# Maxima transposed between the score pairs, exponentials 11 steps behind the maxima, weighings 2 behind them

**Trace summary.** How to read it: one execution, slowest core, us unless ns; L and a number is a source line. 1 busy time by engine, 2 the same in 40 slices (tenths; PEclk the granted TensorE clock), 3 DMA queues, 4 the chain that set the end, 5 groups by cost and what they waited for, 6 DMA issues and landing times.

```text
span 290.4 us, 4278 instructions
## 1 busy us (share of the span) xinstructions
PE 271.2 (93%) x1579; PEld 129.0 (44%) x1579; DVE 197.8 (68%) x227; ACT 174.9 (60%) x212; POOL 160.1 (55%) x145
## 2 busy tenths in 40 slices
PE   8999988989899999999999999999999788899964
PEld 7447552334344444455444544454445223353422
DVE  6488775676776777876776688866776877764221
ACT  3333465666667676766477676765676766657830
POOL 3950989999999999963000699800000999400000
PEclk9999997999999999999999999999999999999997
DMA  6848294692739042991179034951196001011002
GB/s 211 262 152 242 86 201 156 109 145 87 245 74 143 3 163 75 161 251 53 63 128 161 6 144 89 142 172 38 41 167 122 0 3 37 1 38 37 0 0 74
DMA packets 16020, 31.11 MB, mean 107 GB/s; under 512 B 2232, under 2 KB 8248, under 8 KB 14656
## 3 DMA queue, kind: packets, MB, share of 16 engines
q1 hardware_dynamic: 15168, 30.15, 44.4%
q10 hardware_dynamic: 832, 0.69, 0.8%
HBM read 20.21 MB, written 10.49 MB: 106 GB/s over the span
## 4 chain that ended last, share of the span: by engine, by line
PE 70%; DVE 17%; issue 4%; DMA 3%; ACT 2%; SPq 1%; ACTq 0%; POOL 0%; DVEq 0%; POOLq 0%
PE o_ps L1030 16%; PE job_ps L807 13%; DVE maxima L673 13%; PE pair_ps L1002 13%; PE pair_ps L1015 10%; PE job_ps L920 4%; DMA stack<-qk_scratch 3%; DVE qk_lo L689 2%; PE job_ps L819 2%; PE pair_ps L895 2%; PE pair_ps L807 2%; PE pair_ps L1037 2%; PE o_ps L819 1%; PE job_ps L879 1%; PE job_ps L862 1%
## 5 line engine op out<-in xcount | busy, mean ns | idle before, releaser
L673 DVE TENSOR_REDUCE maxima<-pair_ps 128x2 f32<-128x1024 f32 x128 | 155.6, 1222 | 57.9 <-PE pair_ps L1002 57.6
L528 ACT ACTIVATE probs<-pair_ps 128x1024 f32<-128x1024 f32 x128 | 130.9, 1024 | 61.4 <-PE pair_ps L1015 60.6
L1030 PE MATMUL o_ps<-probs,vals 128*32 128x512 f32 x512 | 69.0, 611 | 0.1
L1015 PE MATMUL pair_ps<-stack 49*128 49x512 f32 x256 | 57.3, 443 | 8.6 <-DVE maxima L673 7.5
L1002 PE MATMUL pair_ps<-stack 48*128 48x512 f32 x256 | 63.9, 493 | 0.7 <-DMA stack<-qk_scratch 0.5
L402 POOL TENSOR_TENSOR vals<-v_new,row 128x256 f32<-128x256 f32 x16 | 11.3, 732 | 77.3 <-ACT v_new L558 77.0
L1002 PEld LDWEIGHTS pair_ps<-stack 48*128 48x128 f32 x256 | 24.1, 184 | 48.9 <-issue 39.0
L1015 PEld LDWEIGHTS pair_ps<-stack 49*128 49x128 f32 x256 | 24.3, 185 | 27.6 <-DVE maxima L673 19.6
L501 POOL TENSOR_TENSOR prod<-amap,x_tok 128x1024 f32<-128x1024 f32 x12 | 28.5, 2379 | 0.9
L503 POOL TENSOR_TENSOR y<-y,prod 128x1024 f32<-128x1024 f32 x8 | 19.0, 2377 | 0.6
L1030 PEld LDWEIGHTS o_ps<-probs,vals 128*32 128x32 f32 x512 | 10.1, 108 | 20.1 <-issue 18.3
(11 more groups left out here) (143 smaller groups left out, 295.4 us busy)
## 6 DMA issues: line engine op xcount, KB each, us to landing
stack<-qk_scratch SPq DMA_DIRECT2D x42, 256.0 KB, 6.8
qk_scratch<-qk_hi SPq DMA_DIRECT2D x16, 256.0 KB, 4.0
qk_scratch<-qk_lo SPq DMA_DIRECT2D x16, 256.0 KB, 4.1
x_tok<-x SPq DMA_DIRECT2D x4, 512.0 KB, 10.7
out<-y SPq DMA_DIRECT2D x8, 256.0 KB, 2.1
x_raw<-xT SPq DMA_DIRECT2D x3, 512.0 KB, 5.7
fa_now<-fa_rows SPq DMA_DIRECT2D x4, 256.0 KB, 6.5
stack<-qk_scratch SPq DMA_DIRECT2D x6, 128.0 KB, 3.4
```

The source lines that it names most:

```text
L528: nc.scalar.activation(probs[:, t % 4, :, :], ps[:, :, :], ACT.Exp, scale=SCALE).then_inc(exp_done, 1)
L673: nc.vector.tensor_reduce(maxima[:, gg % 2, :, pair, i], pair_ps[SLOT["S", u]][:, :, :], AX_X, ALU.max, negate=True).then_inc(s_reduced, 1)
L1015: ins = nc.tensor.matmul(pair_ps[SLOT["T", t]][:, a, :], stack[64 * a:64 * a + ROWS + 1, 1, p, j * P:(j + 1) * P], stack[64 * a:64 * a + R ...
L1030: ins = nc.tensor.matmul(o_ps[h * VW:(h + 1) * VW, :], vals[:, j, gg % G * HG + h, :], probs[:, (2 * k + h // 2) % 4, h % 2, :], start=(j ...
```

**Old kernel.**

| | before |
|---|---|
| time, median of 2 runs | 295.23 us (294.34 to 296.13) |
| the profiled execution: time, span | 292.16 us, 290.4 us |
| PE busy | 271.2 us (93%) |
| DVE busy | 197.8 us (68%) |
| ACT busy | 174.9 us (60%) |
| PE share of the chain that ended last | 70% |
| DVE share of that chain | 17% |
| maximum over a pair of scores (L673), mean | 1222 ns, 128 of them |
| exponential (L528), mean | 1024 ns, 128 of them |
| granted TensorE clock, last of 40 slices | 0.7 |

**Computes.**

```python
# B, S, E, H, CD = 4, 512, 256, 16, 64; HD = 16; fi = 0.3 * 0.7; everything float32
qkv = (x @ Wqkv.T + bqkv).reshape(B, S, 3, H, HD).transpose(2, 0, 3, 1, 4)
q, k, v = qkv[0], qkv[1], qkv[2]
attn = softmax(einsum('bhid,bhjd->bhij', q, k) / sqrt(HD), axis=-1)
coh = sigmoid(tanh(concat([x, cs]) @ Wc1.T + bc1) @ Wc2.T + bc2).transpose(0, 2, 1)
mod = attn * coh[..., None]
mod = mod / (mod.sum(-1, keepdims=True) + 1e-08)
fp = layernorm(relu(cs @ We1.T + be1) @ We2.T + be2, ln_g, ln_b)
fa = softmax(einsum('be,se->bs', fp, pe), axis=-1)
mod = (1.0 - fi) * mod + fi * fa[:, None, :, None]
x = x + einsum('bhij,bhjd->bhid', mod, v).transpose(0, 2, 1, 3).reshape(B, S, E) @ Wout.T + bout
# then x = x + (two quaternion products and a gate, which act on each token's 256 features as one fixed map)
```

**Patch.** The table lets exponentials follow 11 instead of 12 steps behind the maxima, and weighings 2 instead of 3 behind those. The jobs max stand between S and T of an even step, one step earlier, on TensorE and on ScalarE; before they came after everything else of an odd step. Other jobs move to other steps. The ring of exponentials has six entries. To find room for it, three smaller tiles share memory with others. After the last tok and back jobs TensorE multiplies ones (4 and 3 matmuls of 128x128), whose result nothing reads. One wait ahead of the loads of the stack is for 2 * half - 2 loads of maxima in place of the larger of that and half.

```diff
@@ -27,9 +27,9 @@
 
 PER_BATCH = G * IT * 2
 STEPS = B * PER_BATCH
-LEAD = 12
-
-LAG = 3
+LEAD = 11
+
+LAG = 2
 
 
 
@@ -39,18 +39,20 @@
 HALF_SLOTS = 3
 
 
-JOB_STEPS = {"max0": 9, "max1": 17, "max2": 25, "max3": 33, "coh0": 2, "coh1": 6, "z": 7, "v1": 10, "zt": 11,
-             "q0": -20, "k0": -18, "q1": -14, "k1": -10, "v0": -6, "field": 27,
-             "tok0": 24, "tok1": 32, "tok2": 40, "tok3": 48, "back0": 36, "back1": 52, "out0": 60, "out1": 62}
+JOB_STEPS = {"max0": 8, "max1": 16, "max2": 24, "max3": 32, "coh0": -10, "coh1": 14, "z": 15, "zt": 17,
+             "v0": -2, "v1": 6, "q0": -22, "k0": -20, "q1": -14, "k1": 2, "field": 23,
+             "tok0": 24, "tok1": 32, "tok2": 40, "tok3": 48, "back0": 36, "back1": 52, "out0": 58, "out1": 60}
 FIRST_STEPS = {"k0": 0, "dq1": 1, "dk1": 2, "q1": 3, "k1": 4, "v0": 5, "v1": 6, "cond": 7, "norms": 7, "coh0": 8,
-               "max0": 9, "fpre": 9, "coh1": 10, "z": 11, "zt": 12, "fpair": 16, "flog": 20}
-SECOND_STEPS = {"q0": -19, "k0": -18}
-LAST_STEPS = {"back0": 34, "tok3": 46, "back1": 47, "out0": 48, "out1": 49}
+               "max0": 9, "fpre": 9, "coh1": 10, "z": 11, "zt": 12, "fpair": 18, "flog": 20, "field": 29}
+SECOND_STEPS = {"q0": -18, "k0": -16, "k1": -10, "coh0": -4}
+LAST_STEPS = {"tok0": 22, "tok1": 30, "back0": 32, "tok2": 38, "tok3": 44, "back1": 45, "out0": 46, "out1": 47}
 BEFORE = ["dq0", "dk0", "q0"]
 
 EARLY = 15
 
-FORE_STEPS = (PER_BATCH * (B - 1) + 38, PER_BATCH * (B - 1) + 42)
+FORE_STEPS = (PER_BATCH * (B - 1) + 34, PER_BATCH * (B - 1) + 36)
+
+BETWEEN = ("max0", "max1", "max2", "max3")
 
 LATE = ("q0", "q1", "k0", "k1", "out0", "out1")
 
@@ -65,10 +67,20 @@
             if b == 0 and name in BEFORE:
                 continue
             table.setdefault(PER_BATCH * b + step, []).append((name, b))
-    return table
+    return {step: sorted(jobs, key=lambda job: job[0] not in BETWEEN) for step, jobs in table.items()}
 
 
 JOBS = jobs_by_step()
+
+
+def between(n):
+    return [job for job in JOBS.get(n, []) if job[0] in BETWEEN]
+
+
+def others(n):
+    return [job for job in JOBS.get(n, []) if job[0] not in BETWEEN]
+
+
 LAST_STEP = max(JOBS)
 ORDER = [(name, 0) for name in BEFORE] + [job for n in range(LAST_STEP + 1) for job in JOBS.get(n, [])]
 PLACE = {job: n for n, job in enumerate(ORDER)}
@@ -101,8 +113,7 @@
 
 
 def bank_number(job):
-
-    return PLACE[job] % 4 if PLACE[job] < EARLY else 1 if job == ("q0", 1) else 0
+    return PLACE[job] % 4 if PLACE[job] < EARLY else 0
 
 
 def before_in_bank(job):
@@ -172,7 +182,9 @@
         coh = sb("coh", [P, 2, IT, H])
         maxima = sb("maxima", [P, 2, 2, 2, IT])
         max_rows = sb("max_rows", [16, P], F32R)
-        probs = sb("probs", [P, 4, 2, S])
+        probs = sb("probs", [P, 6, 2, S])
+
+        dir_part = probs[:, 5].bitcast(F32R)
         v_new = sb("v_new", [P, IT, E])
         v_sum = sb("v_sum", [P, 2, E])
         bv4 = sb("bv4", [P, E])
@@ -200,11 +212,12 @@
         fld = sb("fld", [B, 3, E])
         fbn = sb("fbn", [B, 6])
         fstat = sb("fstat", [B, 8])
-        fexp = sb("fexp", [B, S])
+        fexp = w_dir[0:B, 1, :]
         fpair = sb("fpair", [B, P])
         fpairT = sb("fpairT", [P, B])
         fvec = sb("fvec", [P, KT])
-        fa_now = sb("fa_now", [P, S])
+
+        fa_now = w_dir[:, 0, :]
 
 
         pair_ps = [ctx.enter_context(nc.psum_tensor(f"pair_ps{i}", [P, 2, S], F32)) for i in range(3)]
@@ -307,7 +320,7 @@
                 for side in range(2):
                     sp.wait_ge(side_written[side], 32 * (half + 1))
 
-                wait(sp, max_loaded, 16 * max(2 * half - 2, half))
+                wait(sp, max_loaded, 16 * (2 * half - 2))
 
                 wait(sp, t_filled, 16 * (half - HALF_SLOTS + 1))
                 first = 2 if half == 0 else 0
@@ -523,9 +536,9 @@
                 act.wait_ge(t_filled, t + 1)
                 if t % 2 == 0:
 
-                    wait(act, av_done, t // 2 - 1)
+                    wait(act, av_done, t // 2 - 2)
                 ps = pair_ps[SLOT["T", t]]
-                nc.scalar.activation(probs[:, t % 4, :, :], ps[:, :, :], ACT.Exp, scale=SCALE).then_inc(exp_done, 1)
+                nc.scalar.activation(probs[:, t % 6, :, :], ps[:, :, :], ACT.Exp, scale=SCALE).then_inc(exp_done, 1)
 
             def x_high(b):
                 act.wait_ge(ld_x, 16 * (b + 1))
@@ -655,12 +668,14 @@
             for n in range(LAST_STEP + 1):
                 if n == 8:
                     x_high(1)
+                for job in between(n):
+                    evacuate(job)
                 if LEAD <= n < STEPS + LEAD:
                     exponentials(n - LEAD)
                 k = weigh_at(n)
                 if k is not None and k % IT == IT - 1 and k // IT != G * B - 2:
                     attention_out(k // IT)
-                for job in JOBS.get(n, []):
+                for job in others(n):
                     evacuate(job)
 
         @block.vector
@@ -939,6 +954,10 @@
                 pe.wait_ge(pool_step, 2)
                 nc.tensor.matmul(bank(job)[0:B, 0:E], n_ones[0:1, 0:B], srow[0:1, SMALL_BE2:SMALL_BE2 + E],
                                  start=False, stop=True).then_inc(job_filled, 1)
+
+            def multiply_ones(slot, count):
+                for n in range(count):
+                    nc.tensor.matmul(pair_ps[slot][:, 0, 0:P], n_ones[:, :], n_ones[:, :], start=True, stop=True)
 
             def run_job(job):
                 kind = job[0].rstrip("0123")
@@ -1028,19 +1047,20 @@
                         pe.wait_ge(*read_out(last_in_bank(1)))
                 for h in range(HG):
                     ins = nc.tensor.matmul(o_ps[h * VW:(h + 1) * VW, :], vals[:, j, gg % G * HG + h, :],
-                                           probs[:, (2 * k + h // 2) % 4, h % 2, :], start=(j == 0), stop=(j == IT - 1))
+                                           probs[:, (2 * k + h // 2) % 6, h % 2, :], start=(j == 0), stop=(j == IT - 1))
                 ins.then_inc(av_done, 1)
 
 
             pe.wait_ge(pool_step, 2)
-            for n in range(10):
-                nc.tensor.matmul(pair_ps[0][:, 0, 0:P], n_ones[:, :], n_ones[:, :], start=True, stop=True)
+            multiply_ones(0, 10)
             pe.wait_ge(ld_x, 16)
             for name in BEFORE:
                 run_job((name, 0))
             for n in range(LAST_STEP + 1):
                 if n < STEPS:
                     scores_for_max(n)
+                for job in between(n):
+                    run_job(job)
                 if LEAD <= n < STEPS + LEAD:
                     scores(n - LEAD)
                 k = weigh_at(n)
@@ -1048,8 +1068,12 @@
                     weigh_values(k)
                 if n in FORE_STEPS:
                     output_fore(FORE_STEPS.index(n))
-                for job in JOBS.get(n, []):
+                for job in others(n):
                     run_job(job)
+                    if job in (("tok3", B - 1), ("back1", B - 1)):
+
+                        pe.wait_ge(exp_done, STEPS)
+                        multiply_ones((OUT_SLOT + 1) % 3, 4 if job[0] == "tok3" else 3)
 
 
 def kernel(x, cond_256, L0_cond_Wqkv, L0_cond_bqkv, L0_cond_Wout, L0_cond_bout, L0_cond_Wc1, L0_cond_bc1,
```

More of the change, by code:

```diff
@@ L166, in build @@
         qk_lo = sb("qk_lo", [P, 2, S], F32R)
-        dir_part = sb("dir_part", [P, 2, S], F32R)
         stack = sb("stack", [P, 2, HALF_SLOTS * 4, S], F32R)
@@ L326, in load_field @@
                 sp.wait_ge(fa_written, 16)
-                sp.dma_start(fa_now[:, :], fa_rows[b:b + 1].to_broadcast([P, S])).then_inc(fa_loaded, 16)
+                sp.dma_start(fa_now, fa_rows[b:b + 1].to_broadcast([P, S])).then_inc(fa_loaded, 16)
             def store(b):
@@ L347, in _ @@
                     sp.wait_ge(fatt_done, 1)
-                    sp.dma_start(fa_rows, fexp[:, :]).then_inc(fa_written, 16)
+                    sp.dma_start(fa_rows, fexp).then_inc(fa_written, 16)
                 load_field(b)
@@ L472, in _ @@
             pool.wait_ge(frec_done, 1)
-            nc.gpsimd.tensor_scalar(fexp[:, :], fexp[:, :], fstat[:, 7:8], FI, ALU.mult,
+            nc.gpsimd.tensor_scalar(fexp, fexp, fstat[:, 7:8], FI, ALU.mult,
                                     ALU.mult).then_inc(fatt_done, 1)
@@ L615, in field_logits @@
                 act.wait_ge(fmax_done, 1)
-                nc.scalar.activation(fexp[:, :], bank(job)[0:B, :], ACT.Exp, bias=fstat[:, 5:6],
+                nc.scalar.activation(fexp, bank(job)[0:B, :], ACT.Exp, bias=fstat[:, 5:6],
                                      accum_out=fstat[:, 6:7]).then_inc(fexp_done, 1)
@@ L730, in attention_back @@
                     wait_job(dve, ("out1", b - 1))
-                nc.vector.scalar_tensor_tensor(out=oT[:, blk, :], in0=fa_now[:, :], scalar=fvec[:, blk:blk + 1],
+                nc.vector.scalar_tensor_tensor(out=oT[:, blk, :], in0=fa_now, scalar=fvec[:, blk:blk + 1],
```

**Forecast.** The prediction took a loop between two engines, no engine's throughput, to bound the kernel where the change acts. Gains of 1.5 us at the maxima and 2, 1 and 1 us at the end, 5.5 to 6 us, gave 289 us, range 284 to 294.5.

**After the run.** Change in run time: +4.4%.

| | before | after |
|---|---|---|
| time, median | 295.17 us (293.24 to 297.51, 10 runs) | 311.65 us (306.46 to 315.29, 11 runs) |
| ratio to before, 95% interval | | 1.0445 (1.0378 to 1.0512): slower |
| the profiled execution: time, span | 292.16, 290.4 us | 309.37, 307.5 us |

The ratio leaves out the slower executions of a kernel, so it is smaller than that of the two medians. The forecast was 289 us.

A forecast was written before the change was run, and what follows sets the result against it.

The forecast's parts named there:

- Its way of ending slower: At the 64 weighing groups: the shorter lag makes each wait some 0.1 to 0.2 us for its exponential; then 299 us.
- their transposes would hide under VectorE's maximum: Between the score pairs: the maxima's 16 transposes of 0.28 us each hide under the maximum, up to 4 us.
- 1.5 us of gain: At the moved maxima's transposes: gain booked after setting ScalarE's evacuation, DMA issue and delayed weighings against the hiding.
- 0.2 us for each of the 16 groups of maxima: At weighings of these pairs: evacuation and DMA issue ahead of the exponential delay them an estimated 0.2 us, 3 us in all.
- two steps fewer: At the end, after the last scores: two steps fewer at about 1 us each, 2 us of gain.
- behind the last scores: At the last scores: output jobs that held TensorE for 1.00 us of issue and more come two steps earlier, 1 us gain.
- the multiplications by ones: Ahead of the final eight output matmuls (3.29 us at clock 0.7): they should keep the clock up, 1 us gain.

**Why the prediction was wrong.**

**What made it slower.** The prediction was 289 us; the kernel took 311.65 us, 1.0445 of the time before. The main cause is a small transfer that waits behind large ones. The projection k1 of each batch's second half moved twelve steps later, so in batches 2 and 3 six loads of 256 KB and one of 512 KB leave about 5 us before the 8 KB of maxima that the next transposed scores need. These landed 7.93 and 9.04 us after their issue, where undisturbed ones take 1.7 to 1.9 us; TensorE stood 2.6 and 5.5 us, and its clock was at half for 3.4 and 10.2 us from about the ends of the two gaps on. In the trace the two stretches of eight steps around them hold 13 of the 17 us that were lost. Ordering the loads behind the maxima, with nothing else changed, brought the ratio from 1.0445 to 1.0273; putting k1 back brought it to 1.0236. The late k1 does this only together with the rest of the change: alone in the kernel before it cost nothing (ratio 1.0001).

The second cause is the lag of 2. Each group's maxima now occupy ScalarE ahead of an exponential that the weighings are already waiting for: 16 waits, 6.5 us in all. A lag of 4 alone brought the ratio to 1.0343. Both remedies together gave 1.0033 (0.9989 to 1.0078), which accounts for the loss, though not for the missing gain: up to the last maximum that kernel is still 3.9 us behind the one before, and its shorter end gives back 3.0 us. By the middle values each remedy is worth more once the other is in (3.1 points for the load and 2.4 for the lag, against 1.7 and 1.0), and the load is the larger of the two either way; the intervals of the two remedies alone overlap. How large the lag's part is depends on the clock: with the loads in order, the traced spans at lag 2 and 4 were 292.9 and 291.3 us, only 1.6 us apart, at clocks of 0.998 and 0.994, while three other executions at lag 2 had 0.970 to 0.987 and took 5 to 9 us longer than the traced one.

**The step that failed.** The prediction costed TensorE, VectorE and ScalarE, and passed over the moves of jobs in the table, whose effect is on the queue of transfers: the loads of the second half start when k1 is written. It put this at nothing, without a reason; measured were 8.1 us of waits and 13 us in the two stretches around them. Its way of ending slower, all 64 weighing groups waiting 0.1 to 0.2 us for exponentials, 299 us, named the second cause only; the waits came at 16 places, up to 1.1 us each.

**The maxima.** That their transposes would hide under VectorE's maximum was right: the transpose of 0.22 us in the chain stands between the score pairs. That it would leave 1.5 us of gain was not. The evacuation, DMA issue, exponential and weighings form one chain of 0.28 + 0.52 + 1.03 + 1.07 us, and the weighings wait for it. The prediction had seen this and put it at 0.2 us for each of the 16 groups of maxima, 3 us in all; the waits were 0.4 us on average, 6.5 us in all, so the term was half of what it should have been. With the loads in order the 32 steps from 32 to 64 took 62.9 us against 63.0 before; with the lag of 4 besides they took 62.2 us. But from step 64 to 96 they took 63.6 us with the loads in order and 63.2 us with the lag of 4 besides, against 62.9 before. So a gain of 0.8 us stands in one batch and not in the next, and that it comes from the moved transposes isn't shown, since other jobs moved too.

**The end.** Forecast were 2 us from two steps fewer, 1 us behind the last scores and 1 us from the multiplications by ones. The last eight matmuls went from 3.29 to 1.98 us and the issue time behind the last scores from 1.00 to 0.51 us, so taken alone the first gave 1.3 us and the second 0.5 us. But from the last maximum to the end only 0.7 us were gained, 29.4 to 28.8. The low clock had only moved: before it was at half from 283.4 to 286.8 us, in the last eight matmuls, after from 296.0 to 299.4 us, shortly ahead of them, where weighings and four transposes took 0.9 and 0.4 us longer, as much as the last matmuls had gained. What the multiplications by ones do for the clock isn't shown, as no run left them out. And the two steps fewer gained nothing: in the last steps an exponential of 1.03 us and weighings of 1.07 us follow each other on the chain. With the loads in order and the clock full up to the last microsecond, that end took 27.5 us at a lag of 2 and 26.4 us at a lag of 4, which has two steps more and as many as the kernel before: the tail shorter in steps was the longer one in time.

**The clock.** The prediction took it as given but for the last slice. In the changed kernel it was at half behind the two gaps, again from 265.3 to 268.7 us, behind two short waits of TensorE, of 0.46 us for a maximum and 0.36 us for an exponential, and from 296.0 to 299.4 us. With the loads in order, one execution kept 0.998 and took 294.81 us, others at 0.970 to 0.987 took 299.8 to 303.99. That the waits for exponentials lower the clock in those isn't shown: only the first was traced, and it has all 16 of these waits with the clock full through them.

**What stays open.** Why the late k1 alone, put into the kernel before, cost nothing (294.53 us), though its maxima's loads took 5.35 and 5.43 us, was argued and not tried. TensorE needed them only about 13 us after the train of loads had started, and waited 1 us twice. In the changed kernel it needs them 9 to 10 us after it. The lead of 11 in place of 12 and loads that start 1.1 and 0.4 us later against the steps may account for that; the lead was not tried alone. Why a small load arrives with the train ahead of it isn't settled either. The Trainium skill, DMA: Bandwidth & Descriptors, section Queues, rings and completion order, says that each DMA engine takes turns between queues packet by packet, and that a transfer's semaphore increment lands only after every earlier write of that DMA engine, across its queues. By the first rule alone 8 KB on another queue would pass quickly once they stand in line, and 7.93 and 9.04 us to landing do not look like that. The second would make the increment late, but the trace has late data: the first of the 8 KB moved 6.73 and 8.07 us after the issue (undisturbed 1.2 to 1.3 us), after some 1.3 MB of the train, and the second load landed 0.7 us behind its last packet. Whether those packets stood in their queue all that time or were made late no run here shows.

**What to carry to other kernels.**

When a table of jobs is re-ordered, follow each moved job to the transfer that it releases, and put the bulk loads behind the small load that the next matmuls wait for; one semaphore wait removed both gaps here, with the same bytes. A shorter pipeline is faster only while each stage is done before the next asks: look at the busiest moment of the engine between, not at its mean. Fewer steps behind the last scores are not less time if two engines then take turns. Price a gap on TensorE at more than its length, since the matmuls behind it may run at half the clock.

**What the runs showed of the hardware.**

- A load of 8 KB from ScalarE's queue, issued 5 to 9 us after a train of loads on SP's queue had started, landed 12.9 to 14.7 us after that start, in four cases of two kernels; undisturbed it took 1.7 to 1.9 us. In the changed kernel its packets moved only 6.7 and 8.1 us after the issue, so the data was late and not only the signal.
- In a gap of 5.5 us the granted clock stayed full for 5 us, then fell to half, and it was back at full 10.2 us later, though TensorE worked again for nearly all of that time. Around a gap of 2.6 us it fell only 0.2 us after the work had resumed, and was back after 3.4 us.
- Short waits alone did not always lower it: with the loads in order, the clock stayed full through 16 waits of TensorE for exponentials (6.5 us in all, up to 1.1 us each).
